# Graph network on one core: the last two layer norms with their means subtracted by TensorE and the degree division folded into the variance

**Profile.** How to read it: one execution, slowest core, us unless ns; L and a number is a source line. 1 busy time by engine, 2 the same in 40 slices (tenths; PEclk the granted TensorE clock), 3 DMA queues, 4 the chain that set the end, 5 groups by cost and what they waited for, 6 DMA issues and landing times.

```text
span 4681.9 us, 58152 instructions
## 1 busy us (share of the span) xinstructions
PE 2592.8 (55%) x9278; PEld 1506.0 (32%) x9278; DVE 3737.3 (80%) x10249; ACT 955.6 (20%) x2522; POOL 3353.7 (72%) x2970
## 2 busy tenths in 40 slices
PE   5777777777777750000037777785777600777730
PEld 5544444444444430000013333452333300333310
DVE  7788888888888886654038888897888898888889
ACT  2222222222322222222001111371000011000011
POOL 4477777777777775777778888267777656777767
PEclk9655555555555555555557777896888855888865
DMA  8300000000000013332111111141000022000024
GB/s 265 103 13 13 13 13 13 13 13 13 13 13 13 13 20 132 105 110 75 27 30 24 24 24 24 44 145 42 12 12 12 10 108 113 12 12 12 12 78 145
DMA packets 194908, 221.07 MB, mean 47 GB/s; under 512 B 111661, under 2 KB 169916, under 8 KB 194874
## 3 DMA queue, kind: packets, MB, share of 16 engines
q1 hardware_dynamic: 107290, 173.91, 11.5%
q0 software_dynamic: 87584, 46.82, 6.5%
HBM read 114.29 MB, written 106.23 MB: 47 GB/s over the span
## 4 chain that ended last, share of the span: by engine, by line
POOL 26%; issue 19%; DVE 9%; DMA 6%; PE 1%; ACT 1%; DVEq 1%; POOLq 0%; SPq 0%; ACTq 0%
POOL xg L777 19%; POOL by_dst L765 5%; DMA edge_rows<-by_dst 3%; DVE xs L1661 1%; DMA edge_rows<-in_edge_attr_dram 1%; POOL xg L784 1%; DVE arena L1704 1%; DVE small L1696 1%; DVE xs L1645 1%; DMA x<-arena 1%; DMA by_dst<-edge_rows,at_four 1%; DVE small L1709 1%; DVE arena L1719 0%; PE psum L1229 0%; DVE arena L1633 0%
## 5 line engine op out<-in xcount | busy, mean ns | idle before, releaser
L1229 PE MATMUL psum<-arena 128*128 128x256 f32 (+1 forms) x2928 | 1207.5, 541 | 1360.2 <-DVE arena L1817 1353.2
L777 POOL DMA_INDIRECT xg<-x,at_four x1173 | 1227.4, 1046 | 353.0 <-issue 317.0
L1229 PEld LDWEIGHTS psum<-arena 128*128 128x128 f32 x2928 | 563.6, 241 | 2005.2 <-DVE arena L1817 2000.4
L1815 DVE TENSOR_SCALAR arena<-row_no,keys 128x128 f32<-128x128 f32 x1464 | 425.1, 290 | 421.9 <-ACT arena L1061 216.3
L1817 DVE SCALAR_TENSOR_TENSOR arena<-attr,keys,arena 128x256 f32 (+1 forms) x1464 | 715.3, 489 | 2.6
L1828 DVE TENSOR_TENSOR xs<-xs,psum 128x256 f32 x1470 | 608.1, 414 | 1.9 <-DVE xs L1828 0.8
L765 POOL DMA_INDIRECT by_dst<-edge_rows,at_four x391 | 436.2, 1116 | 190.8 <-issue 115.5
L689 POOL DMA_INDIRECT xg<-in_x_dram,dst_at x391 | 403.6, 1032 | 153.8 <-issue 130.2
L1153 PE MATMUL psum<-w_b,arena 32*128 32x160 f32 x784 | 351.8, 550 | 0.0
L1151 PE MATMUL psum<-w_a,arena 128*128 128x160 f32 x784 | 338.0, 535 | 1.2 <-ACT arena L891 1.2
L689 POOL DMA_INDIRECT st<-state_even,src_at x196 | 201.2, 1026 | 140.3 <-DMA state_odd<-arena 79.1
(11 more groups left out here) (207 smaller groups left out, 4779.5 us busy)
## 6 DMA issues: line engine op xcount, KB each, us to landing
x<-arena SPq DMA_DIRECT2D x48, 768.0 KB, 3.5
xg<-x,at_four POOLq DMA_INDIRECT x1173, 2.5
state_even<-arena SPq DMA_DIRECT2D x16, 840.0 KB, 4.5
state_odd<-arena SPq DMA_DIRECT2D x16, 840.0 KB, 6.1
arena<-state_even SPq DMA_DIRECT2D x16, 840.0 KB, 4.5
arena<-state_odd SPq DMA_DIRECT2D x16, 840.0 KB, 6.7
arena<-x SPq DMA_DIRECT2D x16, 768.0 KB, 5.2
x_plain<-arena SPq DMA_DIRECT2D x16, 768.0 KB, 3.3
```

What stands on the lines that cost most here:

```text
L777: nc.gpsimd.indirect_dma_start(xg[m][:, t, :], None, xt[l], bass.IndirectOffsetOnAxis(at_four[m][:, t:t + 1], 0), bounds_check=bound[NT - ...
L1229: nc.tensor.matmul(bank(b, HB * w), picked[b], spread_flat[b][:, 0:HB * w], start=True, stop=True).then_inc(step_out, 1)
L1815: v.tensor_scalar(picked[b], row_no[:, :], keys[:, ds(t, 1), 1], None, ALU.is_equal)
```

**Timings so far.**

- time, median of 3: 4679.39 us
- profiled execution, its own time: 4683.64 us
- its span: 4681.9 us
- TensorE busy: 55% (2592.8 us), clock over the span 0.638
- VectorE busy: 80% (3737.3 us)
- GpSimd busy: 72% (3353.7 us)
- ScalarE busy: 20% (955.6 us)
- node stage 2: from about 3765 to 3975 us of the span
- node stage 3: from about 4510 to 4680 us

**Reference program.**

```python
edge_index = jnp.stack([src, dst])
x = _layernorm(x + spline_attention(x, edge_index, edge_attr_2, ...))
x = _layernorm(x + gine(x, edge_attr_32, ...))
# mean over the incoming edges
x = _layernorm(x + segment_sum(x[src], dst) / max(deg, 1)[:, None])
# degree-free sum with a factor before and one after
x = _layernorm(x + segment_sum((x * node_vec1)[src], dst) * node_vec1_n2)

def _layernorm(x, axis=-1, eps=1e-05):
    m = mean(x); v = var(x)
    return (x - m) / sqrt(v + eps)
```

**Patch.** In node stages 2 and 3 TensorE multiplies the chunk of `xs` by the identity into three banks of PSUM and adds the negative means, broadcast over the features, in a second accumulating pass; set s of the buffers has banks 3s to 3s+2. ScalarE squares from PSUM, and VectorE makes the product with the reciprocal deviation from PSUM. In stage 2 the sums stay multiplied by the degree: (d x - d m) / sqrt(d^2 v + d^2 eps) is the same as (x - m) / sqrt(v + eps), so `deg` now holds d^2 * eps, which VectorE adds to the variance. ScalarE clears `xs`. GpSimd keeps the product with node_vec1 in stage 2 and that with node_vec1_n2 in stage 3.

```diff
 def nodes(l):                                         # GpSimd
     def finish(i, s, n):
-        pool.wait_ge(n_rstd, in_layer(l, i, s) + 1)
-        pool.sem_inc(pool_turns, 1)
-        if l == 3:
-            nc.gpsimd.tensor_tensor(x_of(i, s, n), y[s][:, 0:n, :], factor(small[:, s, 7, 0:n], n),
+        if l == 1:
+            pool.wait_ge(n_rstd, in_layer(l, i, s) + 1)
+            pool.sem_inc(pool_turns, 1)
+            nc.gpsimd.tensor_tensor(sq[s][:, 0:n, :], y[s][:, 0:n, :], factor(small[:, s, 7, 0:n], n),
                                     ALU.mult).then_inc(n_done, 1)
...
-        if before(i, s):
+        if l < 3 and before(i, s):
             finish(*before(i, s))
...
 def square(i, s, n):                                  # ScalarE
-        nc.scalar.activation(sq[s][:, 0:n, :], y[s][:, 0:n, :], ACT.Square, scale=D ** -0.5).then_inc(n_squared, 1)
+        of = y[s][:, 0:n, :] if l < 2 else chunk_banks(s, n)
+        nc.scalar.activation(sq[s][:, 0:n, :], of, ACT.Square, scale=D ** -0.5).then_inc(n_squared, 1)
+        if l == 2:
+            act.sem_inc(act_turns, 1)
+            copy(xs[:, ds(cols(i, s), n), :],
+                 zero[:, 0:1].unsqueeze(2).to_broadcast([P, n, D])).then_inc(n_next, 1)
...
+def join(l):                                          # TensorE
+    def all_of(n, m):
+        return min(512 // D, n - m * (512 // D))
+    def body(i, s, n):
+        pieces = [m for m in range(3) if all_of(n, m) > 0]
+        wait(pe, n_done, in_layer(l, i, s) - 1)
+        if l == 3:
+            pe.wait_ge(n_added, added_at(l, i, s) + 1)
+        for m in pieces:
+            w = all_of(n, m)
+            o = psum[:, 3 * s + m, 0:w * D]
+            last = nc.tensor.matmul(o, ident[:, :], xs[:, ds(cols(i, s) + m * (512 // D), w), :],
+                                    start=True, stop=False)
+        pe.wait_ge(n_mean, part_of(l, i, s) + 1)
+        for m in pieces:
+            w = all_of(n, m)
+            mean = small[:, s, 5, m * (512 // D):m * (512 // D) + w]
+            last = nc.tensor.matmul(psum[:, 3 * s + m, 0:w * D], ident[:, :],
+                                    mean.unsqueeze(2).to_broadcast([P, w, D]), start=False, stop=True)
+        last.then_inc(n_centred, 1)
+    chunks(pe, body)
...
 def nodes(l):                                         # VectorE
-    def scale_sum(i, s, n):
-        v.tensor_tensor(x_of(i, s, n), x_of(i, s, n), wide(deg[:, ds(cols(i, s), n)], n),
-                        ALU.mult).then_inc(n_scaled, 1)
-    def clear_sum(i, s, n):
-        dve.sem_inc(dve_turns, 1)
-        v.tensor_copy(x_of(i, s, n), zero[:, 0:1].unsqueeze(2).to_broadcast([P, n, D])).then_inc(n_next, 1)
     def finish(i, s, n):
         dve.wait_ge(n_rstd, in_layer(l, i, s) + 1)
-        v.tensor_tensor(sq[s][:, 0:n, :], y[s][:, 0:n, :], wide(small_of(s, 7, n), n),
+        dve.sem_inc(dve_turns, 1)
+        v.tensor_tensor(x_of(i, s, n) if l == 3 else sq[s][:, 0:n, :],
+                        y[s][:, 0:n, :] if l == 0 else chunk_banks(s, n), wide(small_of(s, 7, n), n),
                         ALU.mult).then_inc(n_done, 1)
     def total(i, s, n):
...
+        if l > 1:
+            wait(dve, n_centred, in_layer(l, i, s) - 1)
         dve.sem_inc(dve_turns, 1)
         c.step(v.tensor_reduce(small_of(s, 5, n), x_of(i, s, n), AX_X, ALU.add))
+        if l > 1:
+            c.wait()
+            v.tensor_scalar(small_of(s, 5, n), small_of(s, 5, n), -1.0 / D, None,
+                            ALU.mult).then_inc(n_mean, 1)
     def centre(i, s, n):
+        if l > 1:
+            return
...
     def variance(i, s, n):
         dve.wait_ge(n_squared, in_layer(l, i, s) + 1)
         v.tensor_reduce(small_of(s, 6, n), sq[s][:, 0:n, :], AX_X, ALU.add).then_inc(n_var, 1)
+        if l == 2:
+            dve.wait_ge(n_var, in_layer(l, i, s) + 1)
+            v.tensor_tensor(small_of(s, 6, n), small_of(s, 6, n), deg[:, ds(cols(i, s), n)],
+                            ALU.add).then_inc(n_eps, 1)
     def body(i, s, n):
-        if l == 2:
-            scale_sum(i, s, n)
-        else:
+        if l != 2:
             add(i, s, n)
         if last:
             variance(*last)
         total(i, s, n)
         if last:
             invert(*last)
         centre(i, s, n)
-        if l == 2:
-            dve.wait_ge(n_centred, in_layer(l, i, s) + 1)
-            clear_sum(i, s, n)
-        if l == 0:
-            if next_:
-                scale_even(*next_)
-                scale_odd(*next_)
-            if last:
-                finish(*last)
+        if l == 0 and next_:
+            scale_even(*next_)
+            scale_odd(*next_)
+        if last:
+            finish(*last)
...
 if l == 1:                                            # VectorE, after node stage 1
     after_nodes(dve, 1)
-    v.reciprocal(deg, deg).then_inc(n_share, 1)
+    link(v.tensor_tensor(deg, deg, deg, ALU.mult))
+    link(v.tensor_scalar(deg, deg, LN_EPS, None, ALU.mult))
```

More of the change, by code:

```diff
@@ L245, in gnn_program @@
         factors_cleared = sem("factors_cleared")
-        pool_turns, sp_turns, dve_turns = sem("pool_turns"), sem("sp_turns"), sem("dve_turns")
+        pool_turns, sp_turns, dve_turns, act_turns = (sem("pool_turns"), sem("sp_turns"), sem("dve_turns"),
+                                                      sem("act_turns"))
         edges_in, root_in, spline_in, mlp_in = sem("edges_in"), sem("root_in"), sem("spline_in"), sem("mlp_in")
@@ L284, in gnn_program @@
         n_weighted, n_next = sem("n_weighted"), sem("n_next")
+        n_mean, n_eps = sem("n_mean"), sem("n_eps")
         m_h, m_turned, m_turned_sb, m_hid, m_hid_sb, m_out, m_out_sb, m_back, m_back_used = (
@@ L466, in scaled_at, with part_of, chunk_banks @@
         def scaled_at(l, i, s):
-            return in_layer(max(l - 1, 0), i, s)
+            return in_layer(l // 3, i, s)
+        def part_of(l, i, s):
+            return (l - 2) * (CHUNKS + 1) + 2 * i + s
+        def chunk_banks(s, n):
+            return psum[:, 3 * s:3 * s + 3, :].rearrange("p b f -> p (b f)")[:, 0:n * D].rearrange(
+                "p (c w) -> p c w", w=D)
         def added_at(l, i, s):
@@ L814, in finish @@
                 def finish(i, s, n):
-                    pool.wait_ge(n_rstd, in_layer(l, i, s) + 1)
-                    pool.sem_inc(pool_turns, 1)
-                    if l == 3:
-                        nc.gpsimd.tensor_tensor(x_of(i, s, n), y[s][:, 0:n, :], factor(small[:, s, 7, 0:n], n),
+                    if l == 1:
+                        pool.wait_ge(n_rstd, in_layer(l, i, s) + 1)
+                        pool.sem_inc(pool_turns, 1)
+                        nc.gpsimd.tensor_tensor(sq[s][:, 0:n, :], y[s][:, 0:n, :], factor(small[:, s, 7, 0:n], n),
                                                 ALU.mult).then_inc(n_done, 1)
-                        return
-                    nc.gpsimd.tensor_tensor(sq[s][:, 0:n, :], y[s][:, 0:n, :], factor(small[:, s, 7, 0:n], n),
-                                            ALU.mult).then_inc(n_done, 1)
                     pool.wait_ge(n_done, in_layer(l, i, s) + 1)
@@ L827, in finish @@
                                                 ALU.mult).then_inc(n_next, 1)
-                    else:
+                    elif l == 2:
                         wait(pool, x_stored[s], stored(l, i - 1, s))
@@ L842, in nodes @@
                 chunks(pool, body)
-                finish(HALF, 0, TAIL)
+                if l < 3:
+                    finish(HALF, 0, TAIL)
             for l in (1, 2, 3):
@@ L949, in square @@
                         wait(act, n_weighted, 2 * i + s - 1)
-                    nc.scalar.activation(sq[s][:, 0:n, :], y[s][:, 0:n, :], ACT.Square, scale=D ** -0.5).then_inc(n_squared, 1)
+                    of = y[s][:, 0:n, :] if l < 2 else chunk_banks(s, n)
[4 more added lines that the diff above has]
+                             zero[:, 0:1].unsqueeze(2).to_broadcast([P, n, D])).then_inc(n_next, 1)
                 def deviation(i, s, n):
-                    act.wait_ge(n_var, in_layer(l, i, s) + 1)
+                    if l == 2:
+                        act.wait_ge(n_eps, 2 * i + s + 1)
+                    else:
+                        act.wait_ge(n_var, in_layer(l, i, s) + 1)
                     nc.scalar.activation(small[:, s, 7, 0:n], small[:, s, 6, 0:n], ACT.Sqrt,
-                                         bias=ln_eps[:, 0:1]).then_inc(n_std, 1)
+                                         bias=(zero if l == 2 else ln_eps)[:, 0:1]).then_inc(n_std, 1)
                 def turn(step, k, c, n):
@@ L1271, in mlp @@
                             stage(*b)
+            def join(l):
[19 more added lines that the diff above has]
+                chunks(pe, body)
             for l in (1, 2, 3):
                 edges(l)
+                if l > 1:
+                    after_edges(pe, l)
+                    join(l)
                 if l == 1:
@@ L1589, in nodes @@
             def nodes(l):
```

(16 more changed lines are left out.)

**After the run.** The kernel now needs 1.1% less time.

The changed kernel takes 4629.32 us (median of 4 runs, 4628.17 to 4631.96), the kernel before 4679.86 us (median of 4 runs; the first three had 4679.39): ratio 0.9893, 95% interval 0.9876 to 0.9911, so 50.5 us faster. The prediction had 100 us.

A forecast was written before the change was run, and what follows sets the result against it. VectorE was taken to set the pace of both node stages. Savings of 77 and 25 us, some 6 us of delay and 4 us returned by tails made 100 us less: 4580 us, range 4560 to 4622.

The forecast's parts named there:

- the ring: Both node stages: mean columns 2.6, square 1.55, variance 1.74, next sum 1.74, scaling and semaphores 0.4, so 8.0 us a chunk.
- the pass over the means: Both node stages: TensorE's 1536 mean columns cost about 2.6 us a chunk at the high clock, 5.1 at the low one.
- VectorE's product from PSUM: Both node stages: the normalizing product, moved from GpSimd to VectorE, takes about 1.75 us, by the subtraction it replaces.
- The ring of the old stage 3: Last stage before: 9.85 us a chunk, from VectorE's 6.2 us, GpSimd's product and the last 1.6 us of VectorE's addition.
- the clock in node stage 2: TensorE's clock may dip, as to 0.80 and 0.95 in other stages, so 8.5 us a chunk was taken.
- a clock that stays low: Both node stages: chunks of 10.7 and 10.5 us, a gain of about 31 us, the kernel 4648 us.
- GpSimd's burst in node stage 3: GpSimd's rescalings, now unthrottled, delay VectorE's first additions by some 6 us.
- the addition of the degree term: Node stage 2: it lengthens the chunk from 8.0 to 8.2 us, before any allowance for the clock.
- starts and tails: Node stages: shorter tails return 4 us.
- full chunks: Each node stage has 16 such chunks and a tail; savings were counted as 16 x 4.8 and 16 x 1.55 us.

**Why the prediction had the direction right and the size twice too large.**

**What made the kernel faster.** Before, VectorE stood twice a chunk behind GpSimd in node stage 2: its clearing of the sums took 3.30 us and the product with the reciprocal degree 4.32 us, each ending only after the GpSimd product beside it. With GpSimd at rest the clearing took 0.96 us and the product 1.75 us:

```profile
3744.55 0.96 DVE L1667 COPY xs<-zero 128x1536 f32<-128x1536 f32 x1 [0.15 <-DVE arena L1704]
3745.43 1.75 DVE L1661 TENSOR_TENSOR xs<-xs,hat 128x1536 f32<-128x1536 f32 x1
```

(the timeline of the kernel before, first chunk of the stage). The Trainium skill has this in "SBUF — State Buffer", section "SBUF: two separate sides": some of VectorE's instructions, those with two inputs in SBUF among them when GpSimd's instruction reads SBUF too, contend with GpSimd for one shared pair of ports, which is locked for a whole instruction. The trace agrees: the product with two inputs in SBUF took 4.32 us against 1.75. The main cause of the measured outcome is the removal of this double wait. The clearing moved to ScalarE alone, with all else as before, took the stage from 219.8 to 167.1 us and the kernel to 0.9889 of its time before, against 0.9893 with the whole change. Next to that, the rest of the change lost 6.7 us in node stage 2 (173.8 against 167.1) and 6.2 in edge stage 2 (below), and won 11.7 us in node stage 3 (173.9 to 162.2), where it takes a product off GpSimd and the subtraction off VectorE.

**Right: the bottleneck, the ring and its order.** The prediction said that the new ring (the steps that one chunk has to pass before the next can) is TensorE's pass over the means, the square, the variance, the next sum and the hand-overs. It is, in both stages. In stage 3 it was put at 8.3 us and is 8.13 us after the first three chunks. VectorE's product from PSUM was put at 1.75 us and takes 1.76 us, beside a working GpSimd too. The ring of the old stage 3 was misread, without harm: its terms (6.2 us on VectorE with the subtraction, GpSimd's product of 4.26, 1.6 of the addition) add up to 12.1 us, while the distance is 9.85. From the variance reduction to GpSimd's product are 4.05 us (4570.44 to 4574.49), and the subtraction runs beside that product. The saving was taken from whole distances and not from these terms.

**Wrong, the largest term: the clock in node stage 2.** The step that failed is the pass over the means, put at 2.6 us by a rate read at the high clock. The prediction allowed 0.3 us for a small dip and took 8.5 us a chunk, by the mean clocks of an edge stage (0.80) and of the perceptron stage (0.95). The chunk takes 9.8 to 10.6 us, near the 10.7 that the prediction gave for a clock that stays low. TensorE has nothing to do for 3.15 us between its pass over x and the means; the clock then falls from 1.00 to 0.51 (2.4 to 1.2 GHz) for about 3.3 us, and it falls upon the very pass that is in the ring, which takes 4.25 us instead of 2.84. The mean clock of the stage is 0.83, no lower than the 0.80 that the prediction went by; a mean does not say that the slow part lies on the path. Cutting the idle time in two, with the pass over x made to wait for the square before it and no work added, gave clock 0.97, 8.9 us a chunk and 22.7 us back; filling it with useless matmuls gave 1.00 and 20.5 us of the stage back; making the two idle stretches of stage 3 into one of 3.59 us brought its clock from 1.00 to 0.81 and cost 30.1 us, about 10 of them (an estimate) for the longer order. In the Trainium skill, "TensorE: Matmul & The Clock Gate", section "HAM oscillation — how this bites in real kernels", a matmul kernel waits for its data in every iteration, TensorE's clock drops over each wait and the price is paid each time. The trace agrees that the price comes again with every wait, here once a chunk; the clock fell about 1.3 us after work had begun again.

**Wrong, mis-sized: GpSimd's burst in node stage 3.** Freed of its second product, GpSimd does all 17 rescalings back to back in 52 us. The prediction priced this at 6 us, as delay of VectorE's additions. In the three slow chunks the additions lost 1.0 us in all (2.12, 1.98 and 2.12 instead of 1.75). A tiny operation in the ring, the scaling of 48 means, lost 4.5 (2.06, 0.19 and 2.77 instead of 0.19). TensorE's passes over the means lost 6.1 (4.54, 4.54 and 5.49 instead of 2.84), as its clock fell after the waits. Letting GpSimd rescale only two chunks ahead gave 10.4 us back and a clock of 0.99 instead of 0.84 there; on top of the remedy for stage 2 it gave 7.0 (158.4 to 151.4), so the size varies with the profile.

**Wrong, mis-sized: the addition of the degree term.** It was put at 0.2 us a chunk. Between the starts of the two reductions lie 2.23 us (3808.74 to 3810.97) where stage 3 has 1.67: 0.21 us of work and 0.35 us of hand-overs to itself. With the clock at 0.97 to 1.00 a chunk of stage 2 is 8.9 us and not 8.5, though the 8.5 held 0.3 us for the clock: 0.4 us in each of 16 chunks, some 6 us.

**Wrong sign: starts and tails.** They were to return 4 us. What lies outside the distances between variance reductions took 0.6 us more in sum: 1.1 less in stage 2, 1.7 more in stage 3. There the first variance reduction comes 16.9 us after the edge stage instead of 13.3. TensorE's first pass over x, which the old stage did not have, takes 5.42 us at a granted clock of 0.50.

**Not foreseen: edge stage 2 is 6.2 us longer** (548.7 against 542.5 us), though its code is the same. GpSimd's gather instructions there take 1056 ns instead of 1041, 391 of them. First before, then after:

```profile
L777 POOL DMA_INDIRECT xg<-x,at_four x391 | 406.9, 1041 | 120.9 <-issue 118.8 <-ACT at_four L1052 2.1
L787 POOL DMA_INDIRECT xg<-x,at_four x391 | 413.0, 1056 | 121.0 <-issue 118.9 <-ACT at_four L1068 2.1
```

The kernel before with the clearing moved alone has 1042 ns and 543.0 us, the changed kernel with both remedies 1055 ns; so it comes with the other parts of the change. In edge stage 3 the same instructions take 1058 to 1059 ns in both kernels, and the stage 549.5 us: edge stage 2 has lost an advantage that it had over edge stage 3. What gave it that is open; no run was made for it.

**The sum.** The prediction was 49.3 us too far (4580 against 4629.3). The clock in stage 2 accounts for 22.7, the burst for 10.4 less the 6 foreseen, the degree term for about 6, starts and tails for about 5, edge stage 2 for about 6: together some 44. With both remedies (the later pass over x in stage 2, the paced GpSimd in stage 3) the two stages take 151.0 and 151.4 us, 91 us less than before. Most of the remaining 5 lies in the last two distances of stage 2, which the prediction counted as full chunks: with both remedies they are 5.0 us shorter than before (18.2 to 13.2), not 9.6.

**What to carry to other kernels.**

- Ask of each idle stretch of TensorE how long it is in one piece and what stands right behind it. In a kernel that waits once a chunk, price that work at the low clock too. Work that could run in the gap anyway (here the pass over x) is best put in its middle, not at its beginning: this cost one wait and gave 22.7 us.
- Before rewriting a stage, price the operations of VectorE that last until GpSimd's operation ends. Moving one of them, the clearing, to ScalarE, where it takes 1.45 us beside GpSimd's product, was worth as much as the rewrite.
- An engine relieved of work may run ahead without bound; give it a wait that paces it, if what it holds is needed by the engine that sets the time.

**What the runs showed of the hardware that was not expected.**

- The clock need not fall in the idle stretch itself. In node stage 2 of the changed kernel one chunk has 1.00 while TensorE idles (3799.6 to 3802.7) and falls about 1.3 us after work has begun again, to 0.51 for 3.3 us. At the start of its node stage 3 the clock was at 0.50 before the work came back at 4508.48:

```profile
4507.20:4508.40 1.20, 0.00 (x0) 0.00 (x0) 1.20 (x2) 0.00 (x0) 1.20 (x2) 0.50 0.00 0
```

- An operation of VectorE on 48 elements a partition can take as long as a GpSimd product on 1536 (2.77 us): it began and ended with one. The reductions (1.74 us) and the product from PSUM (1.76 us) ran beside GpSimd at their own speed.
- 1536 columns more of fp32 matmuls in each chunk made the stage 20.5 us faster.
